# Attention with Grassmann scores: the dots in 32-row tiles, squares carried to the mixing rows by DMA

**Trace summary.** The page is one execution under the profiler, slowest core; times in us unless marked ns, Lnnn a source line. Parts: engine busy times, 40 slices in busy tenths (PEclk is TensorE's granted clock), DMA queues, the critical chain, the costliest instruction groups (busy, mean ns, idle before and its releaser), DMA issues. The chain is left out here.

```text
span 3463.9 us, 96269 instructions
## 1 busy us (share of the span) xinstructions
PE 2915.4 (84%) x33544; PEld 1681.5 (49%) x33544; DVE 2456.3 (71%) x4907; ACT 1943.2 (56%) x5700; POOL 1401.2 (40%) x1738
## 2 busy tenths in 40 slices
PE   7888887599980089999999999999999999577776
PEld 3344443477760045555555555555555555354544
DVE  7999999344438756666666666666666666588888
ACT  5665565233330056666666666666666666477776
POOL 0000000000000168777777778777777777000000
PEclk9988888799995599999999999999999999698988
DMA  2222221244442011111111111111111110122222
GB/s 67 68 62 65 62 69 55 69 132 133 129 125 31 30 31 33 32 40 31 31 31 37 35 31 31 33 40 31 31 31 38 34 31 23 54 75 68 75 68 68
DMA packets 217386, 187.34 MB, mean 54 GB/s; under 512 B 96715, under 2 KB 179756, under 8 KB 217198
## 3 DMA queue, kind: packets, MB, share of 16 engines
q1 hardware_dynamic: 174110, 164.14, 16.9%
q10 hardware_dynamic: 40176, 11.21, 1.5%
q0 software_dynamic: 3040, 11.21, 0.8%
HBM read 114.51 MB, written 71.96 MB: 54 GB/s over the span
## 5 line engine op out<-in xcount | busy, mean ns | idle before, releaser
L1144 POOL TENSOR_SCALAR d_prob<-d_prob,d_inv 128x228 f32<-128x228 f32 x1536 | 1282.5, 852 | 364.8 <-DVE d_inv L1378 364.8
L1316 ACT ACTIVATE d_prob<-d_mix_ps,d_low 128x228 f32<-128x228 f32 x1536 | 671.5, 450 | 628.9 <-DVE d_low L1371 628.9
L1371 DVE TENSOR_REDUCE d_low<-d_mix_ps 128x2 f32<-128x456 f32 x768 | 450.1, 627 | 539.1 <-PE d_mix_ps L1210 539.1
L1197 PE MATMUL d_dots_ps<-d_k_on,d_spread 97*32 97x228 f32 x11776 | 648.3, 360 | 1.8 <-DVE d_spread L1362 1.8
L1197 PEld LDWEIGHTS d_dots_ps<-d_k_on,d_spread 97*32 97x32 f32 x11776 | 344.8, 110 | 413.3 <-issue 191.8
L1388 DVE COPY d_prob_t<-d_turn_ps 128x480 f32<-128x480 f32 (+1 forms) x768 | 449.5, 627 | 2.5 <-PE d_turn_ps L1226 2.5
L1210 PE MATMUL d_mix_ps<-d_square,d_mix_w 64*64 64x456 f32 (+1 forms) x3072 | 382.1, 552 | 1.9 <-issue 1.8
L1306 ACT ACTIVATE d_square<-d_dots_ps 128x456 f32<-128x456 f32 (+1 forms) x768 | 373.2, 552 | 4.8 <-PE d_dots_ps L1197 4.8
L1581 PE MATMUL e_hid_ps<-e_part,e_w1q 96*128 96x384 bf16 x1368 | 288.8, 358 | 84.6 <-DVE e_part L1734 84.6
L1316 ACT ACTIVATION_READ_ACCUMULATOR d_prob<-d_mix_ps,d_low 128x1 f32 x1536 | 313.3, 204 | 0.0
L1226 PEld LDWEIGHTS d_turn_ps<-d_ident,d_prob 60*128 60x128 f32 x5888 | 224.2, 138 | 166.5 <-issue 166.5
(11 more groups left out here) (162 smaller groups left out, 4176.0 us busy)
## 6 DMA issues: line engine op xcount, KB each, us to landing
s_qk_t<-b_qk_t SPq DMA_DIRECT2D x64, 342.0 KB, 3.0
d_qk_t<-s_qk_t SPq DMA_DIRECT2D x64, 342.0 KB, 3.6
a_window<-windows SPq DMA_DIRECT2D x49, 306.0 KB, 2.8
a_patch_t<-patches_t SPq DMA_DIRECT2D x49, 256.0 KB, 3.0
e_h<-s_h SPq DMA_DIRECT2D x38, 288.0 KB, 3.6
e_h_again<-s_h SPq DMA_DIRECT2D x38, 288.0 KB, 2.9
out<-e_res POOLq DMA_DIRECT2D x38, 288.0 KB, 3.2
b_h<-s_tokens SPq DMA_DIRECT2D x64, 96.0 KB
```

Source lines behind the costliest of these rows:

```text
L1144: last = nc.gpsimd.tensor_scalar(p, p, inv[q % 2][:, s, c:c + 1], None, ALU.mult)
L1197: last = nc.tensor.matmul(dots_ps[u][rows:rows + QUAD, N * c:N * c + N], spread[b][:, f, 8 * q + 4 * u + 2 * c + s, :], k_on[b][:, f, :], ...
L1316: last = nc.scalar.activation(prob[q % 3][s][:, c, 0:N], mix_ps[s][:, N * c:N * c + N], ACT.Exp, scale=-1.0, bias=low[q % 2][:, s, c:c + 1 ...
L1371: nc.vector.tensor_reduce(low[q % 2][:, s, :], mix_ps[s][:, 0:2 * N].rearrange("p (c n) -> p c n", c=2), AX_X, ALU.min).then_inc(lows_done, 1)
```

**Timings so far.**

| | before |
|---|---|
| time, median of 3 runs | 3460.34 us |
| profiled execution, its span | 3465.53 us, 3463.9 us |
| busy over the span: TensorE, VectorE, ScalarE, GpSimd | 84%, 71%, 56%, 40% |
| loads of an image's values issued from 1400 to 2900 us | 56 |
| bytes moved by DMA from 1400 to 2900 us | 50.15 MB, mean 33 GB/s |

**Task.**

```python
def _L0_attn_ref(x, qkv_w, qkv_b, grassman_scale, conv_w, conv_b, proj_w, proj_b):
    Bs, Ns, C = x.shape                      # 64, 228, 192
    H, d = (NUM_HEADS, C // NUM_HEADS)       # 12, 16
    qkv = (x @ qkv_w.T + qkv_b).reshape(Bs, Ns, 3, H, d).transpose(2, 0, 3, 1, 4)
    q, k, v = (qkv[0], qkv[1], qkv[2])
    qgr = jnp.linalg.qr(q, mode='reduced')[0]
    kgr = jnp.linalg.qr(k, mode='reduced')[0]
    dots = jnp.einsum('bhnd,bhmd->bhnm', qgr, kgr)
    attn_g = dots * dots * grassman_scale
    cat = jnp.concatenate([attn_g, attn_g], axis=1)
    mixed = jnp.einsum('oc,bcnm->bonm', conv_w, cat) + conv_b[None, :, None, None]
    attn = jax.nn.softmax(mixed, axis=-1)
    out = jnp.einsum('bhnm,bhmd->bhnd', attn, v)
    out = out.transpose(0, 2, 1, 3).reshape(Bs, Ns, C)
    return out @ proj_w.T + proj_b
```

**Change tried.** The queries are no longer spread. `on` multiplies queries and keys by their factors into 32-partition tiles, one head of 16 channels in each (3 PSUM banks by 4 groups of partitions); ScalarE copies the keys and VectorE the queries out. `dots` takes each head from its own 32-row tile of TensorE, 120 queries by 228 keys at a time, three heads (from three different row tiles) into three banks. ScalarE squares these 120 rows, four times per image. GpSimd then issues 24 DMA transfers per image that carry the squares from the layout by head (queries on the partitions) to the layout by query group (5 queries x 12 heads on the partitions) that the mixing reads: each carries 60 rows of 456 numbers to 5 partitions. All this is done one image ahead. The exponentials no longer sum; a column of ones beside each head's values gives the sums with the outputs, which are copied out, transposed so that the queries are on the partitions, divided by the sums, transposed back, copied and projected. GpSimd no longer touches the probabilities, VectorE no longer inverts the sums of every quad, and the probabilities have two buffers rather than three. The images have six whole quads (240 rows, 12 of them padding).

The diff, cut to its core (most removed lines are those of the functions above):

```diff
+SLOTS = 12
...
+NQ = SLOTS // 2
+NPAD = NQ * QN
+HALF_N = N // 2
+ROWS_P = SLOTS * 2 * SUB
+GROUPS = 4
+PER_GROUP = H // GROUPS
...
+        rinv_wide = sb("rinv_wide", [C, 4, 2, QUAD])
+        q_on = two(sb, "q_on", [128, 3, NPAD])
+        k_on = two(sb, "k_on", [128, 3, N])
+        by_head = [sb(f"by_head{k}", [ROWS_P, PER_GROUP, 2 * N]) for k in range(GROUPS)]
+        by_query = two(sb, "by_query", [128, SLOTS, 2 * N])
...
+        dots_ps = ps("dots_ps", [128, 3, 512])
...
+        def members(k):
+            return [(cc, k - (k > cc)) for cc in range(4) if cc != k]
...
-            def norm(i, b, q):
...
+            def relay(i, b, k):
+                g = 2 * i + b
+                pool.wait_ge(squared, GROUPS * g + k + 1)
+                pool.wait_ge(mixed, atleast0(NQ * (g - 1)))
                 pool.sem_inc(pool_fence)
...
+                for slot, (cc, bank) in enumerate(members(k)):
+                    row = SUB * HG * (cc // 2) + 2 * bank + cc % 2
+                    for s in range(2):
+                        to = HALF_ROWS * s + row
+                        pool.dma_start(by_query[b][to:to + HG * (SUB - 1) + 1:HG],
+                                       by_head[k][SLOTS * SUB * s:SLOTS * SUB * (s + 1), slot, :]).then_inc(relayed[k], 16)
...
+            def on(i, b):
                 g = 2 * i + b
                 pe.wait_ge(qk_in[b], 16 * (i + 1))
                 pe.wait_ge(blocks_done, g + 1)
...
+                pe.wait_ge(squared, GROUPS * g)
+                pe.sem_inc(fence)
+                for t in range(2):
+                    for cc in range(4):
+                        for bank in range(3):
+                            rows = slice(QUAD * bank, QUAD * bank + QUAD)
+                            last = nc.tensor.matmul(dots_ps[QUAD * cc:QUAD * cc + QUAD, bank, N * t:N * t + N],
+                                                    rinv_wide[rows, 2 * t + cc // 2, cc % 2, :],
+                                                    qk_t[b][rows, 2 * t + cc // 2, :], start=True, stop=True)
...
+            def dots(i, b, k):
+                g = 2 * i + b
+                pe.wait_ge(q_on_done, g + 1)
+                pe.wait_ge(squared, GROUPS * g + k)
+                pe.sem_inc(fence)
+                for t in range(2):
+                    for slot, (cc, bank) in enumerate(members(k)):
+                        rows = slice(QUAD * cc, QUAD * cc + HD)
+                        last = nc.tensor.matmul(dots_ps[0:ROWS_P, slot, N * t:N * t + N],
+                                                q_on[b][rows, bank, HALF_N * t:HALF_N * t + ROWS_P], k_on[b][rows, bank, :],
+                                                start=True, stop=True)
+                last.then_inc(dots_done, 1)
...
+            def mix(i, b, q):
                 g, n = 2 * i + b, number(i, b, q)
...
+                if q == 0:
+                    for k in range(GROUPS):
+                        pe.wait_ge(relayed[k], 16 * 2 * PER_GROUP * (g + 1))
                 pe.wait_ge(exp_done, 2 * n)
...
-                pe.wait_ge(normed, n + 1)
+                pe.wait_ge(exp_done, 2 * n + 2)
...
+                    pe.wait_ge(res_done, g)
+                else:
+                    pe.wait_ge(raw_done, 2 * g + 1)
+                for r in range(lo, hi):
+                    for t, keys in tiles:
+                        for group in range(4):
+                            x, rows = 4 * r + group, QUAD * group
+                            last = nc.tensor.matmul(natural(out_ps[rows:rows + QUAD, NPAD * (r - lo):]),
+                                                    v32[b][0:keys, t, x, :], prob_t[b][0:keys, t, x, :],
+                                                    start=t == 0, stop=t == 1)
...
+            def lay(i, b, t):
+                g = 2 * i + b
+                pe.wait_ge(raw_done, 2 * g + 2)
+                pe.wait_ge(scaled, 2 * g + t)
+                for r in range(3):
+                    last = nc.tensor.transpose(out_ps[0:ROWS_P, 128 * r:128 * r + 128],
+                                               o_raw[:, r, ROWS_P * t:ROWS_P * t + ROWS_P], ident[:])
+                last.then_inc(laid, 1)
+            def give_back(i, b):
+                g = 2 * i + b
+                pe.wait_ge(scaled, 2 * g + 2)
+                for c in range(2):
+                    for t in range(2):
+                        at = NPAD * c + ROWS_P * t
+                        last = nc.tensor.transpose(out_ps[0:C, at:at + ROWS_P], o_n[:, t, C * c:C * c + C],
+                                                   ident[0:ROWS_P, 0:ROWS_P])
+                last.then_inc(returned, 1)
...
+            def outputs(i, b, part):
+                if part == 0:
+                    weigh(i, b, 0, 2)
+                if part == 1:
+                    weigh(i, b, 2, 3)
+                if part in (2, 3):
+                    lay(i, b, part - 2)
+                if part == 4:
+                    give_back(i, b)
+                if part == 5:
+                    project(i, b)
...
+                    if exists(*quad(i, b, q, -1)[:2]):
+                        turn(*quad(i, b, q, -1))
+                    if q == 0 and exists(*before(i, b, 2)):
+                        outputs(*before(i, b, 2), 5)
+                    if q > 0 and exists(*before(i, b)):
+                        outputs(*before(i, b), q - 1)
+                    if q < GROUPS and exists(*after(i, b)):
+                        dots(*after(i, b), q)
+                    if q == 4 and exists(*after(i, b, 2)):
+                        on(*after(i, b, 2))
...
+            def squares(i, b, k):
+                g = 2 * i + b
+                act.wait_ge(dots_done, GROUPS * g + k + 1)
+                act.wait_ge(relayed[k], 16 * 2 * PER_GROUP * g)
+                nc.scalar.activation(by_head[k][:], dots_ps[0:ROWS_P, :, 0:2 * N], ACT.Square).then_inc(squared, 1)
...
-                        last = nc.scalar.activation(prob[q % 3][s][:, c, 0:N], mix_ps[s][:, N * c:N * c + N], ACT.Exp,
-                                                    scale=-1.0, bias=low[q % 2][:, s, c:c + 1],
-                                                    accum_out=total[q % 2][:, s, c:c + 1])
+                        last = nc.scalar.activation(prob[q % 2][s][:, c, 0:N], mix_ps[s][:, N * c:N * c + N], ACT.Exp,
+                                                    scale=-1.0, bias=low[q % 2][:, s, c:c + 1])
...
+            def raw(i, b, part):
+                g = 2 * i + b
+                lo, hi = ((0, 2), (2, 3))[part]
+                act.wait_ge(weighed, 2 * g + part + 1)
+                act.wait_ge(laid, 2 * g)
+                nc.scalar.activation(o_raw[:, lo:hi, :], view(out_ps[:], [NPAD, hi - lo], [1, NPAD]),
+                                     ACT.Copy).then_inc(raw_done, 1)
+            def channels(i, b):
+                g = 2 * i + b
+                act.wait_ge(returned, g + 1)
                 act.wait_ge(projected, g)
...
+                    if q == 0 and exists(*before(i, b, 2)):
+                        channels(*before(i, b, 2))
+                    if q in (2, 3) and exists(*before(i, b)):
+                        raw(*before(i, b), q - 2)
+                    if 1 <= q <= GROUPS and exists(*after(i, b)):
+                        squares(*after(i, b), q - 1)
+                    if q == 5 and exists(*after(i, b, 2)):
+                        keys(*after(i, b, 2))
                     exps(i, b, q)
...
+            def queries(i, b):
+                g = 2 * i + b
+                dve.wait_ge(k_on_done, g + 1)
+                nc.vector.tensor_copy(q_on[b][:, :, 0:N], dots_ps[:, :, 0:N]).then_inc(q_on_done, 1)
...
+            def scales(i, b, t):
+                g = 2 * i + b
+                dve.wait_ge(laid, 2 * g + t + 1)
+                dve.wait_ge(returned, g)
+                nc.vector.reciprocal(o_inv[:, t, :], view(out_ps[0:ROWS_P, HD:], [QUAD, H])).then_inc(inv_done, 1)
+                dve.wait_ge(inv_done, 2 * g + t + 1)
+                nc.vector.tensor_tensor(view(o_n[:, t, :], [HD, H], [1, HD]), view(out_ps[0:ROWS_P], [QUAD, H], [1, HD]),
+                                        view(o_inv[:, t, :], [1, H], [0, HD]), ALU.mult).then_inc(scaled, 1)
...
+                    if q == 1 and exists(*before(i, b, 2)):
+                        residual(*before(i, b, 2))
+                    if q >= 4 and exists(*before(i, b)):
+                        scales(*before(i, b), q - 4)
                     lows(i, b, q)
...
```

More of the change, by code:

```diff
@@ L988, in attend @@
         v32 = two(sb, "v32", [128, 2, H, 2 * HD])
[L989 to L994, removed]
+        h = two(sb, "h", [HALF_N, 2, D])
+        res = two(sb, "res", [HALF_N, 2, D])
+        rinv_wide = sb("rinv_wide", [C, 4, 2, QUAD])
@@ L995, in attend @@
+        q_on = two(sb, "q_on", [128, 3, NPAD])
+        k_on = two(sb, "k_on", [128, 3, N])
+        by_head = [sb(f"by_head{k}", [ROWS_P, PER_GROUP, 2 * N]) for k in range(GROUPS)]
```

(163 more changed lines are left out.)

125 lines of the change are left out of this document (42 added, 83 removed).

**Effect.** The edit cost 8.2% of the run time.

The changed kernel takes 3743.7 us (4 runs, 3741.48 to 3750.42) against 3460.16 us: ratio 1.0822, 95% interval 1.0803 to 1.0841, 283.5 us slower.

A forecast was written before the change was run, and what follows sets the result against it. The loop of mixing, minima and exponentials was to set the pace: 6 x 3.6 = 21.6 us plus about 1 us waiting, 22.6 us per image against 26.8; 269 us less, about 3190 us. Predicted 3200 us, between 3110 and 3390 us.

The forecast's parts named there:

- The loop of mixing, minima and exponentials: Attention stage, each quad: 3.47 us with a handoff, about 3.6 us, sets the pace; 6 x 3.6 = 21.6 us per image.
- The dots: TensorE, attention stage: from 10.1 us per image to 24 matmuls in 8 rounds of about 0.36 us, 2.9 us.
- An issue on GpSimd: GpSimd, attention stage: 24 transfers per image at 0.55 us each, 13.2 us, off the path.
- The sum for the undisturbed case: Whole kernel: 22.6 us per image instead of 26.8, 64 images, 269 us less, about 3190 us.
- About 1 us of waiting at the start of an image for the last transfers to land: Start of each image: about 1 us of waiting, added to 21.6 us to give 22.6 us per image.
- off the path: GpSimd's 24 transfers per image, 13.2 us in all, were claimed not to set the pace.
- The other way to be slower: GpSimd transfers of 60 scattered rows at 1.2 us: 28.8 us per image, about 3590 us; slower had chance 0.14.

**Why the prediction was wrong.**

The prediction was 3200 us, by 22.6 us per image where the kernel before took 26.8; measured were 3743.7 us and 30.6 us per image.

**Main cause.** The first mixing of each image waits for the last squares to land: in the image read TensorE pauses 3.95 us, its granted clock falls to 0.50, and the two quads behind such a pause take 7.41 and 6.50 us. With the mixing reading a fixed tile, all transfers and dots still made, the clock of the stage was 0.99, these quads took 4.03 and 4.30 us, an image 21.83 us and the kernel 3190.66 us. The one wait is thus worth 553 us, and without it the change is 270 us faster than the kernel before.

**What held.** The loop of mixing, minima and exponentials was to set the pace with 3.6 us per quad: undisturbed quads take 3.34 to 3.49 us. The dots were to shrink to 2.9 us per image, 8 rounds of 0.36 us; but 0.36 us is the time of one record, and an FP32 matmul leaves two, so that by this price it was 5.8 us. One group takes 1.04 us at a clock of 1.00, four 4.2 us: a smaller saving, and small beside the loss. An issue on GpSimd was put at 0.55 us: it takes 0.585. The sum for the undisturbed case, about 3190 us, is what the fixed tile gave, but that the two agree so closely is luck: without the wait an image took 22.0 us in the mean (mixings from 1263.1 to 2671.1 us) and not 22.6, of which 1 us was to be waiting, and the mixings began 34.2 us later than before, which the sum did not have.

**The step that failed.** "About 1 us of waiting at the start of an image for the last transfers to land." GpSimd's issues were counted as a total, 13.2 us in an image of 22.6, hence "off the path"; when the last of them would land was not worked out. The squares come in four groups, the last in the fifth of six quads: ready at 2027.01 us, 5.45 us before the mixing was otherwise ready (2032.46). From there it was 2.61 us to the first issue (1.16 of them behind the group before; for the rest the profile names no wait), 3.44 us for six issues (2029.62 to 2033.06) and some 3.5 us to the landing at about 2036.5: 9.5 us. Issue and landing alone come to 6.9 us, an estimate from the same rows, so the wait would have stood had GpSimd been free. A total below the period says nothing of the last item's deadline.

**What was left out.** The sum took every duration at a clock of 1.00. In the image read, the excess over 21.83 us is 31.38 - 21.83 = 9.55 us, of which 3.95 are the pause and (7.41 - 4.03) + (6.50 - 4.30) = 5.58 the slower quads. With six products of 456 columns in the pause, which take 4.83 us and behind which few mixings still waited, the clock of the stage was 0.99 and the kernel took 3527.1 us. The products take TensorE's time just as the wait did, and the transfers are still waited for, so at least 217 us of the loss are the clock alone. The profile before had the sign, a granted clock of 0.5 in the slices before the attention in which TensorE was idle (40 slices of the span, in tenths):

```profile
PE   7888887599980089999999999999999999577776
...
PEclk9988888799995599999999999999999999698988
```

The Trainium skill, "TensorE: Matmul & The Clock Gate", section "What's actually happening", calls the throttled state the default, which activity releases. The trace agrees in the direction, 0.50 behind a pause and 1.00 later, but the release came late: TensorE worked without a gap from 2005.17 us, and the clock rose at about 2017.4 us.

**The other way to be slower** was named as issues of 1.2 us on GpSimd; they were not that dear (0.585 us). The side was right, the mechanism not.

**Preparation** was not counted: the mixings begin 40.6 us later, with four fills of 4.6 us on VectorE in a row among the causes.

**What stays open** is how the lateness divides between issue and bytes. With half the columns in each transfer the median landing fell from 3.6 to 2.2 us, TensorE's idle time for it from 4.60 to 2.91 us per image and the kernel took 3606.25 us in one run, so the bytes take part. That the issues on GpSimd do is read from rows and not shown by a run: giving half of them to the sync queue gave 3818.42 us and no answer, as the last data came 9 us after that queue's last issue.

**What to carry to other kernels.**

Work that is carried to another layout ahead of time needs a deadline, not only a total: follow the last item from its producer through issue and landing to the instruction that waits, and compare with the moment at which that instruction is otherwise ready. Where TensorE then pauses, look at the granted clock behind the pause and price the next products at half speed; in the image read here that cost more than the pause (5.58 us against 3.95). A simple test is to let the consumer read a fixed tile and leave all the traffic in: it shows what the dependency costs.

**What the runs showed that I had not expected.**

- Twenty narrow products (56 columns) in the pause kept TensorE busy by the records, and the clock fell to 0.50 under them in two of three images read; with six products of 456 columns there it was 0.99 over the stage.
- Where GpSimd issued all transfers in full, they landed later the busier the DMA engines were: median 3.6 us at a mean busy share of 0.45, 5.2 us at 0.62 (with the six products), 5.4 us at 0.76 (with the mixing reading a fixed tile). That the share is the cause is not shown: with half of them on the sync queue, GpSimd's took 5.1 us at 0.43.
- With half of the transfers on the sync queue, its data came later than GpSimd's. While only they were left (2028 to 2030 us) the DMA busy share was 0.32. The Trainium skill, "DMA: Bandwidth & Descriptors", section "Why a DMA increments its semaphore by 16 and not by 1", lets a transfer run on as many engines, up to 16, as divide the slowest dimension of both sides, on the sync queue always the lowest-numbered; 60 rows to 5 partitions give 5 of 16, 0.31. The trace's share agrees; which engines ran no run here shows.
